# Moving the softmax scale from the probabilities to the product with V

## The chip, the cores and the metric

The kernel runs on the 8 cores of one Trainium2 chip, four graphs to a core, with no traffic between cores. The metric is the device time of the slowest core in microseconds (us); the figure of a kernel is the median of its runs.

## The reference, cut to what matters

Two graph layers come first (each: products with left, right and lin weights, a masked exponential attention, layer norm, relu), then an attention block with 12 heads of width 32 over 256 nodes, hidden width 384:

```python
x = x + gnn(relu(layernorm(x)), adj)          # 2 layers, fp32
h = relu(layernorm(x))
q, k, v = h @ Wq.T, h @ Wk.T, h @ Wv.T + bv    # 12 heads of 32
scores = einsum('bhqd,bhkd->bhqk', q, k) * 384 ** -0.5 + (adj + adj)
row_nonzero = any(scores != 0, axis=-1, keepdims=True)
p = nan_to_num(softmax(where(row_nonzero, scores, -inf), axis=-1))
out = einsum('bhqk,bkhd->bqhd', p, v).reshape(b, n, h)
x = x + out @ Wo.T + bo
```

## The kernel before

Each core works on four graphs, and every engine follows a fixed list of steps that interleaves them; a step is (graph, kind, indices), on TensorE with the number of the PSUM bank in front. The graph layers are the steps T, G, H, U, X; the attention is CT (transposed input), QK and V (projections), S (scores of one pair: two heads, one block of 128 queries), P (four 128x128 transposes of the pair's probabilities), O (probabilities times V for one chunk of four heads) and Y (output projection). Products in fp32 are made of three passes of split operands (hi, lo), for which ScalarE writes hi and VectorE, or GpSimd, the remainder lo. For each of the 12 pairs of a graph ScalarE takes the exponential and its row sum (EX), VectorE (A; for some pairs ScalarE) finds whether the row had a nonzero score, VectorE inverts the sum (R) and joins the two to a scale per row (RS), and GpSimd multiplies the pair of 128x512 probabilities by it (SC; ScalarE for five of the 48 pairs) before TensorE may transpose them. What sets the order around the change is the semaphore of that scaling: P waits for SC, O for the four P of its chunk, Y for the hi and lo parts of O. Graph 3 has head buffers of its own; graphs 0, 1 and 2 share one set.

Of the kernel before, what the change touches and what calls it, by code (L numbers as in the profile page):

```python
# [31 lines left out]
F32 = mybir.dt.float32  # L32
# [33 lines left out]
OUT_END = {("O", 2, 0): 2, ("O", 2, 1): 3, ("Y", 0, 1): 4, ("Y", 1, 1): 5}  # L66

# [165 lines left out]
    (2, "ldac"), (2, "stack", 1), (2, "stack", 2), (3, "stack", 0), (3, "ldac"), (1, "store"), (3, "stack", 1),  # L233
    (3, "stack", 2), (2, "store"), (3, "store", 0), (3, "store", 1),
)

BANK = {tuple(step): bank for bank, *step in TENSOR_ORDER}


def chunk_place(g, c):

    lane = next(lane for lane in HEAD_LANES if g in lane)
    return (lane.index(g) * KC + c) % CHUNK_BUFS
# [976 lines left out]
```

## Time and profile before

| what | value |
|---|---|
| median of 3 runs (lowest, highest) | 261.32 us (260.72, 261.37) |
| span of the profiled execution, slowest core / fastest core | 259.1 / 254.0 us |
| TensorE busy (matmul) | 234.3 us, 90%, 1744 matmuls |
| VectorE busy | 210.0 us, 81%, 640 instructions |
| ScalarE busy | 154.8 us, 60%, 454 instructions |
| GpSimd busy | 132.6 us, 51%, 173 instructions |

The profiled execution's own time was not taken apart from its span; the three timed runs stand beside it. Two lines of the page show the span in 40 equal slices, a digit for the busy share of each in tenths, and under it the TensorE clock that was granted, in tenths of full speed:

```profile
PE   0498697599999999999999999999999999995995
PEclk9999999599999999999999999999999999999799
```

A busy share is an average: the two ends of the span and its middle have different limits, so each has to be read by itself.

### The profile page before, as it was taken

Reading aid. Unit: us, or ns where it says so; the run is one execution under the profiler, and the core shown is the slowest. Engines: PE = TensorE matmul, PEld = TensorE weight load, DVE = VectorE, ACT = ScalarE, POOL = GpSimd, SP = SyncE. Lnnn points to the kernel's source line nnn. Section 1 sums busy time; section 2 is a strip of 40 time slices with the busy share of each in tenths; the row PEclk is TensorE's granted clock in tenths of the full one; section 3 lists DMA queues with packets and bytes.
Section 4 is the critical chain, followed back from the end, with each engine's and each line's share of the span. In section 5 each row is a group of like instructions: output and inputs, shape, how many; then the busy total and the mean of one; then the engine's idle time right before and its main releaser. Section 6 shows DMA issues by size and latency. Waiting matters only on the chain.

```text
span 259.1 us, 5300 instructions; the slowest of 8 cores (254.0 to 259.1 us)
## 1 busy us (share of the span) xinstructions
PE 234.3 (90%) x1744; PEld 220.3 (85%) x1744; DVE 210.0 (81%) x640; ACT 154.8 (60%) x454; POOL 132.6 (51%) x173
## 2 busy tenths in 40 slices
PE   0498697599999999999999999999999999995995
PEld 0388596599999999999999989988998888983784
DVE  2664857993879889977999898998899999999752
ACT  1634263313422414225636698897998999999770
POOL 2443446535932697309616235855256955466440
PEclk9999999599999999999999999999999999999799
DMA  6999991000310000006500134270246429314011
GB/s 165 306 307 275 313 324 72 4 0 1 123 41 1 3 0 1 3 6 217 173 32 1 46 119 139 67 222 4 88 138 204 164 96 317 134 46 164 0 63 62
DMA packets 19307, 28.78 MB, mean 111 GB/s; under 512 B 1360, under 2 KB 15696, under 8 KB 19152
## 3 DMA queue, kind: packets, MB, share of 16 engines
q1 hardware_dynamic: 19280, 28.45, 34.4%
q8 instruction: 14, 0.23, 0.3%
q14 instruction: 13, 0.11, 0.1%
HBM read 14.29 MB, written 1.57 MB: 61 GB/s over the span
## 4 chain that ended last, share of the span: by engine, by line
PE 71%; SPq 9%; DMA 9%; DVE 7%; issue 2%; POOL 1%; ACT 1%; DVEq 0%
PE ps_bank L1000 48%; DMA layers_b_mask<-in_adj_b 7%; PE ps_bank L1130 6%; PE ps_bank L1083 6%; SPq L468 5%; PE ps_bank L1119 4%; PE ps_bank L1151 2%; DMA heads_b_qk_stack<-heads_b_qk_parts 2%; PE ps_bank L1041 2%; PE ps_bank L1160 1%; SPq L489 1%; DVE layers_a_rstd L827 1%; DVE heads_a_neg_t L946 1%; DVE layers_a_z L833 1%; PE ps_bank L1090 1%
## 5 line engine op out<-in xcount | busy, mean ns | idle before, releaser
L653 POOL TENSOR_TENSOR heads_a_prob<-heads_a_prob,heads_a_row_sum 128x512 f32<-128x512 f32 x31 | 32.4, 1049 | 34.5 <-DVE heads_a_row_sum L968 34.2
L741 ACT ACTIVATE heads_a_prob<-heads_a_neg_t,heads_a_neg_max 128x256 f32<-128x256 f32 x72 | 35.9, 511 | 2.4 <-PE ps_bank L1130 2.2
L946 DVE CUSTOM_DVE_ANT_0 heads_a_neg_t<-ps_bank,heads_a_adj_c 128x256 f32<-128x256 f32 x72 | 27.2, 415 | 0.8 <-PE ps_bank L1119 0.7
L699 ACT ACTIVATE layers_a_g_hi<-ps_bank 128x512 fp32r<-128x512 f32 x18 | 10.7, 594 | 26.3 <-PE ps_bank L1000 26.3
L638 POOL TENSOR_TENSOR layers_a_h_lin_lo<-layers_a_z,layers_a_h_lin_hi 128x384 fp32r<-128x384 f32 x12 | 11.7, 981 | 19.9 <-ACT layers_a_h_lin_hi L713 19.9
L1130 PE MATMUL ps_bank<-always_ident,heads_a_prob 128*128 128x128 f32 x144 | 20.4, 274 | 0.2 <-POOL heads_a_prob L653 0.2
L773 ACT ACTIVATE heads_a_prob_t<-ps_bank 128x512 f32<-128x512 f32 x36 | 19.9, 595 | 0.0
L869 DVE TENSOR_TENSOR layers_a_g_lo<-ps_bank,layers_a_g_hi 128x512 fp32r<-128x512 f32 x18 | 12.4, 687 | 9.0 <-ACT layers_a_g_hi L699 8.9
L1000 PE MATMUL ps_bank<-layers_a_hT_hi,layers_a_hi_left 128*128 128x256 f32 x54 | 16.1, 298 | 3.5 <-POOL layers_a_lo_left L658 2.9
L1130 PEld LDWEIGHTS ps_bank<-always_ident,heads_a_prob 128*128 128x128 f32 x144 | 16.6, 140 | 1.6 <-issue 0.8
L653 POOL TENSOR_TENSOR heads_b_prob<-heads_b_prob,heads_b_row_sum 128x512 f32<-128x512 f32 x12 | 12.5, 1040 | 8.3 <-DVE heads_b_row_sum L968 8.0
L1000 PE MATMUL ps_bank<-layers_a_hT_hi,layers_a_hi_right 128*128 128x256 f32 x54 | 15.7, 290 | 0.0
L1000 PE MATMUL ps_bank<-layers_a_hT_lo,layers_a_hi_right 128*128 128x256 f32 x54 | 15.7, 290 | 0.0
L1000 PE MATMUL ps_bank<-layers_a_hT_hi,layers_a_lo_left 128*128 128x256 f32 x54 | 15.7, 290 | 0.0
L1000 PE MATMUL ps_bank<-layers_a_hT_lo,layers_a_hi_left 128*128 128x256 f32 x54 | 15.6, 290 | 0.0
L1000 PE MATMUL ps_bank<-layers_a_hT_hi,layers_a_lo_right 128*128 128x256 f32 x54 | 15.6, 288 | 0.0
L1000 PE MATMUL ps_bank<-layers_a_g_hi,layers_a_hT_hi 128*128 128x384 f32 x36 | 12.3, 341 | 3.2 <-DVE layers_a_z L883 2.3
L713 ACT ACTIVATE layers_a_h_lin_hi<-layers_a_z 128x384 fp32r<-128x384 f32 x12 | 6.1, 522 | 15.1 <-DVE layers_a_z L883 15.1
L954 DVE TENSOR_REDUCE heads_a_any_t<-heads_a_neg_t 128x2 f32<-128x512 f32 x22 | 14.8, 678 | 0.0
L741 ACT ACTIVATION_READ_ACCUMULATOR heads_a_prob<-heads_a_neg_t,heads_a_neg_max 128x1 f32 x72 | 14.5, 201 | 0.0
L1000 PEld LDWEIGHTS ps_bank<-layers_a_hT_hi,layers_a_hi_left 128*128 128x128 f32 x54 | 10.7, 198 | 4.1 <-issue 3.2
L1119 PE MATMUL ps_bank<-heads_a_qk_stack 128*128 128x256 f32 x72 | 13.5, 299 | 0.0
(260 smaller groups left out, 909.9 us busy)
## 6 DMA issues: line engine op xcount, KB each, us to landing
heads_a_qk_stack<-heads_a_qk_parts SPq DMA_DIRECT2D x36, 256.0 KB, 2.6
heads_b_qk_stack<-heads_b_qk_parts SPq DMA_DIRECT2D x12, 256.0 KB, 3.0
layers_a_x_in<-in_x SPq DMA_DIRECT2D x3, 384.0 KB, 3.8
layers_a_raw_left<-in_w SPq DMA_DIRECT2D x2, 576.0 KB, 9.3
layers_a_raw_right<-in_w SPq DMA_DIRECT2D x2, 576.0 KB, 11.2
layers_a_raw_lin<-in_w SPq DMA_DIRECT2D x2, 576.0 KB, 12.1
layers_a_mask<-in_adj_b SPq DMA_DIRECT2D x3, 384.0 KB, 3.2
always_residual<-in_x SPq DMA_DIRECT2D x3, 384.0 KB, 14.0
```

Of the source, the lines that this page charges most:

```text
L468: sp.dma_start(w_raw[WEIGHTS[k]][:, :, :].rearrange("p c h -> p (c h)"), w[k])\
L638: pool.tensor_tensor(gnn[g].h_lin_lo[:, s, :], gnn[g].h_lin[:, s, :], gnn[g].h_lin_hi[:, s, 0:H].bitcast(F32), ALU.subtract)\
L653: pool.tensor_tensor(pair, pair, scale, ALU.mult).then_inc(prob_ready["pool"].sem(g), 1)
L741: ins = act.activation(heads[g].prob[:, k % PROB_BUFS, i, :], heads[g].neg_t[:, k % 2, i, :], ACT.Exp, bias=heads[g].neg_max[:, col:col + ...
L773: act.activation(heads[g].prob_t[:, chunk_place(g, c), :, 2 * pr:2 * pr + 2, qb * P:(qb + 1) * P], banks[BANK[g, *step]][:, :].rearrange(" ...
L869: dve.tensor_tensor(gnn[g].g_lo[:, c, :], banks[BANK[g, *step]][:, :], gnn[g].g_hi[:, c, :].bitcast(F32), ALU.subtract).then_inc(gnn_free[ ...
L946: ins = dve.tensor_tensor_reduce(heads[g].neg_t[:, k % 2, i, :], banks[BANK[g, *step]][:, i * NODES:(i + 1) * NODES], heads[g].adj_c[:, qb ...
L954: dve.tensor_reduce(heads[g].any_t[:, 2 * k:2 * k + 2], heads[g].neg_t[:, k % 2, :, :], AX.X, ALU.max, apply_absolute_value=True).then_inc ...
L1000: ins = pe.matmul(dst, stationary(a, c), moving(b, c), start=i == 0, stop=i == len(terms) - 1)
L1083: ins = pe.matmul(tile[:, 0:cols], att_parts[a][:, j, col:col + P], lin_parts[b][:, j, 0:cols], start=i == 0, stop=i == len(terms) - 1)
L1119: ins = pe.matmul(tile[:, i * NODES:(i + 1) * NODES], heads[g].qk_stack[:, c % 2, head, 0, col:col + P], heads[g].qk_stack[:, c % 2, head, ...
L1130: ins = pe.transpose(tile[:, col:col + P], heads[g].prob[:, k % PROB_BUFS, i, b * P:(b + 1) * P], ident[:, :])
```

## The change

The probabilities are transposed as the exponential left them (P waits for EX), so SC is gone. R and RS are done once for the four pairs of a chunk. RS writes the scale of each row and head 32 times side by side (`scale`, 128x256), TensorE transposes it in a new step ST (two 128x128 transposes per chunk), ScalarE copies it to SBUF (OS), and VectorE multiplies the product with V by it (O, out of PSUM into `oT`). ScalarE then makes the hi part (OH) and GpSimd the lo part (OL) from SBUF, where VectorE made lo from PSUM before. A few semaphores of the layer norm are merged. The step orders of all engines and the banks of TensorE are new, and with them the order of the loads. In the new TensorE order graph 3 has its steps S and P among those of graph 2, and both Y of graph 2 stand between the last O and the first Y of graph 3. The list has (bank, graph, kind, indices).

```diff
@@ -64,6 +64,7 @@
 
 OUT = {("O", 0): 0, ("O", 1): 1, ("O", 2): 2, ("Y", 0): 3, ("Y", 1): 4}
 OUT_END = {("O", 2, 0): 2, ("O", 2, 1): 3, ("Y", 0, 1): 4, ("Y", 1, 1): 5}
+OUT_SPLIT = {("OL", 0): 0, ("OL", 1): 1, ("OL", 2): 2, ("OL", 2, 0): 2, ("OL", 2, 1): 3}
...
 TENSOR_ORDER = (
-    (0, 0, "T", 0, 0), (1, 0, "T", 0, 1), (1, 0, "G", 0, 0), (0, 0, "G", 0, 1), (1, 0, "G", 0, 2), (2, 1, "T", 0, 0),
-    (3, 0, "H", 0, 0), (0, 1, "T", 0, 1), (4, 0, "H", 0, 1), (2, 0, "U", 0, 0), (3, 0, "U", 0, 1), (0, 1, "G", 0, 0),
-    (3, 1, "G", 0, 1), (0, 0, "X", 0, 0), (2, 0, "X", 0, 1), (3, 1, "G", 0, 2), (0, 1, "H", 0, 0), (2, 1, "H", 0, 1),
-    (4, 0, "T", 1, 0), (1, 0, "T", 1, 1), (3, 1, "U", 0, 0), (4, 1, "U", 0, 1), (1, 0, "G", 1, 0), (2, 0, "G", 1, 1),
...
-    (4, 2, "P", 3), (6, 1, "Y", 1), (5, 2, "S", 8), (0, 2, "P", 4), (2, 2, "S", 9), (4, 2, "O", 0), (6, 2, "S", 10),
-    (1, 2, "P", 5), (5, 3, "QK", 1), (2, 2, "P", 6), (4, 2, "P", 7), (1, 2, "S", 11), (0, 3, "S", 0), (6, 3, "S", 1),
-    (2, 3, "S", 2), (7, 3, "V", 0), (5, 2, "P", 8), (0, 3, "V", 1), (1, 3, "QK", 2), (6, 3, "S", 3), (3, 2, "P", 9),
-    (2, 2, "P", 10), (5, 2, "O", 1), (6, 3, "P", 0), (4, 3, "S", 4), (7, 2, "P", 11), (3, 3, "P", 1), (0, 3, "S", 5),
-    (6, 3, "S", 6), (1, 3, "S", 7), (2, 3, "P", 2), (7, 2, "O", 2), (0, 3, "P", 3), (1, 3, "P", 4), (3, 3, "S", 8),
-    (6, 3, "S", 9), (2, 3, "S", 10), (4, 3, "P", 5), (5, 3, "S", 11), (0, 3, "P", 6), (7, 3, "O", 0), (1, 3, "P", 7),
-    (4, 2, "Y", 0), (0, 3, "P", 8), (5, 2, "Y", 1), (2, 3, "P", 9), (1, 3, "O", 1), (2, 3, "P", 10), (5, 3, "P", 11),
-    (0, 3, "O", 2, 0), (2, 3, "Y", 0, 0), (5, 3, "O", 2, 1), (2, 3, "Y", 0, 1), (0, 3, "Y", 1, 0), (0, 3, "Y", 1, 1),
+    (0, 0, "T", 0, 0), (1, 0, "T", 0, 1), (2, 0, "G", 0, 0), (3, 1, "T", 0, 0), (4, 0, "G", 0, 1), (5, 0, "G", 0, 2),
+    (6, 0, "H", 0, 0), (7, 1, "T", 0, 1), (0, 0, "H", 0, 1), (1, 0, "U", 0, 0), (3, 0, "U", 0, 1), (2, 1, "G", 0, 0),
+    (4, 1, "G", 0, 1), (5, 0, "X", 0, 0), (6, 0, "X", 0, 1), (0, 1, "G", 0, 2), (7, 2, "T", 0, 0), (1, 1, "H", 0, 0),
+    (3, 0, "T", 1, 0), (2, 2, "T", 0, 1), (4, 0, "T", 1, 1), (5, 1, "H", 0, 1), (6, 1, "U", 0, 0), (0, 1, "U", 0, 1),
...
+    (3, 3, "S", 5), (4, 2, "S", 10), (5, 3, "P", 2), (2, 3, "S", 6), (7, 3, "P", 3), (3, 1, "Y", 0), (0, 1, "Y", 1),
+    (5, 2, "S", 11), (4, 2, "P", 8), (1, 3, "S", 7), (7, 3, "P", 4), (6, 3, "P", 5), (2, 2, "O", 0), (1, 2, "ST", 0),
+    (7, 2, "P", 9), (6, 3, "P", 6), (5, 3, "S", 8), (1, 3, "P", 7), (3, 2, "P", 10), (4, 3, "S", 9), (6, 3, "O", 0),
+    (0, 2, "P", 11), (5, 3, "S", 10), (7, 3, "S", 11), (4, 3, "O", 1), (1, 2, "ST", 1), (1, 3, "P", 8), (2, 3, "P", 9),
+    (3, 2, "O", 1), (0, 2, "O", 2), (1, 3, "O", 2, 0), (5, 3, "ST", 0), (2, 2, "ST", 2), (7, 3, "P", 10),
+    (3, 3, "P", 11), (2, 3, "ST", 1), (7, 3, "O", 2, 1), (0, 3, "ST", 2), (3, 2, "Y", 0), (5, 2, "Y", 1),
+    (6, 3, "Y", 0, 0), (6, 3, "Y", 0, 1), (2, 3, "Y", 1, 0), (2, 3, "Y", 1, 1),
 )
...
 BANK = {tuple(step): bank for bank, *step in TENSOR_ORDER}
+
+
+def out_cols(step):
+
+    return slice(0, NODES) if len(step) == 2 else slice(step[2] * P, (step[2] + 1) * P)
+
+
+def out_end(step):
+
+    return OUT["O", step[1]] if len(step) == 2 else OUT_END["O", step[1], step[2]]
...
-            b.oT_hi, b.oT_lo = (arena.cut(n, KC, NODES, dt=F32R) for n in ("oT_hi", "oT_lo"))
+            b.scaleT = Arena(arena.name, arena.end).cut("scaleT", KC, NODES)
+            b.oT_hi = arena.cut("oT_hi", KC, NODES, dt=F32R)
+            b.oT = Arena(arena.name, arena.end).cut("oT", KC, NODES)
+            b.oT_lo = arena.cut("oT_lo", KC, NODES, dt=F32R)
...
-            b.inv_sum = b.row_scale = b.row_sum
+            b.inv_sum = b.row_sum
+            b.scale = arena.cut("scale", NB, HPC, D)
...
-        z_stats = by_layer("z_stats", 2 * NB)
+        z_stats = by_layer("z_stats", 3 * NB)
         z_std = by_layer("z_std", NB)
-        z_eps = by_layer("z_eps", NB)
-        z_den = by_layer("z_den", NB)
-        z_inv = by_layer("z_inv", NB)
+        z_inv = by_layer("z_inv", 2 * NB)
...
-        inv_ready = Count("inv_ready", PAIRS, HEAD_LANES)
-        scale_ready = Count("scale_ready", PAIRS, HEAD_LANES)
-        prob_ready = {engine: Count(f"prob_ready_{engine}", PAIRS, HEAD_LANES) for engine in ("act", "pool")}
+        inv_ready = Count("inv_ready", KC, HEAD_LANES)
+        scale_ready = Count("scale_ready", KC, HEAD_LANES)
+        scaleT_full = Count("scaleT_full", KC, HEAD_LANES)
+        scaleT_ready = Count("scaleT_ready", KC, HEAD_LANES)
         pT_full = Count("pT_full", PAIRS, HEAD_LANES)
         pT_free = Count("pT_free", PAIRS, HEAD_LANES)
         out_hi = Count("out_hi", KC, HEAD_LANES)
+        out_split = Count("out_split", KC, HEAD_LANES)
...
-                elif kind == "SC":
-
-                    k = step[1]
-                    pool.wait_ge(scale_ready.sem(g), scale_ready.at(g, k + 1))
-                    pair = heads[g].prob[:, k % PROB_BUFS, :, :]
-                    scale = heads[g].row_scale[:, 2 * k:2 * k + 2].unsqueeze(2).to_broadcast([P, 2, NODES])
-                    pool.tensor_tensor(pair, pair, scale, ALU.mult).then_inc(prob_ready["pool"].sem(g), 1)
+                elif kind == "OL":
+
+                    c, cols = step[1], out_cols(step)
+                    pool.wait_ge(out_hi.sem(g), out_hi.at(g, OUT_SPLIT[step] + 1))
+                    pool.tensor_tensor(heads[g].oT_lo[:, c, cols], heads[g].oT[:, c, cols],
+                                       heads[g].oT_hi[:, c, cols].bitcast(F32), ALU.subtract)\
+                        .then_inc(out_split.sem(g), 1)
...
-                elif kind == "SC":
-                    k = step[1]
-                    act.wait_ge(scale_ready.sem(g), scale_ready.at(g, k + 1))
-                    for i in range(2):
-                        col = 2 * k + i
-                        ins = act.activation(heads[g].prob[:, k % PROB_BUFS, i, :], heads[g].prob[:, k % PROB_BUFS, i, :], ACT.Copy,
-                                             scale=heads[g].row_scale[:, col:col + 1])
-                    ins.then_inc(prob_ready["act"].sem(g), 1)
...
-                elif kind == "O" and len(step) == 3:
-                    c, cols = step[1], slice(step[2] * P, (step[2] + 1) * P)
-                    act.wait_ge(out_full.sem(g), out_full.at(g, OUT_END[step] + 1))
-                    act.activation(heads[g].oT_hi[:, c, cols], banks[BANK[g, *step]][:, cols], ACT.Copy).then_inc(out_hi.sem(g), 1)
-                elif kind == "O":
+                elif kind == "OS":
                     c = step[1]
                     if c == 0 and out_full.due(g, 0):
 
                         act.wait_ge(out_full.sem(g), out_full.at(g, 0))
-                    act.wait_ge(out_full.sem(g), out_full.at(g, OUT[step] + 1))
-                    act.activation(heads[g].oT_hi[:, c, :], banks[BANK[g, *step]][:, 0:NODES], ACT.Copy)\
+                    act.wait_ge(scaleT_full.sem(g), scaleT_full.at(g, c + 1))
+                    act.activation(heads[g].scaleT[:, c, :], banks[BANK[g, "ST", c]][:, 0:NODES],
+                                   ACT.Copy).then_inc(scaleT_ready.sem(g), 1)
+                elif kind == "OH":
+                    c, cols = step[1], out_cols(step)
+                    act.wait_ge(out_free.sem(g), out_free.at(g, out_end(step) + 1))
+                    act.activation(heads[g].oT_hi[:, c, cols], heads[g].oT[:, c, cols], ACT.Copy)\
                         .then_inc(out_hi.sem(g), 1)
...
                 dve.bn_stats(gnn[g].stats[:, s, :], tile[:, 0:H]).then_inc(z_stats[l].sem(g), 1)
 
                 dve.tensor_scalar(gnn[g].eps_sum[:, s:s + 1], tile[:, H:H + 1], EPS_SUM, EPS_STD, ALU.add, ALU.mult)\
-                    .then_inc(z_eps[l].sem(g), 1)
-                dve.wait_ge(z_stats[l].sem(g), z_stats[l].at(g, 2 * s + 1))
+                    .then_inc(z_stats[l].sem(g), 1)
+                dve.wait_ge(z_stats[l].sem(g), z_stats[l].at(g, 3 * s + 1))
                 dve.bn_aggr(gnn[g].mean_var[:, s, :], gnn[g].stats[:, s, :]).then_inc(z_stats[l].sem(g), 1)
-                dve.wait_ge(z_stats[l].sem(g), z_stats[l].at(g, 2 * s + 2))
+                dve.wait_ge(z_stats[l].sem(g), z_stats[l].at(g, 3 * s + 3))
                 dve.scalar_tensor_tensor(out=gnn[g].z[:, s, :], in0=tile[:, 0:H], scalar=gnn[g].mean_var[:, s, 0:1],
                                          in1=ln_a[l], op0=ALU.subtract, op1=ALU.mult)\
                     .then_inc(gnn_free[l].sem(g), 1)
 
             def gnn_norm_finish(g, l, s):
                 dve.wait_ge(z_std[l].sem(g), z_std[l].at(g, s + 1))
-                dve.wait_ge(z_eps[l].sem(g), z_eps[l].at(g, s + 1))
                 dve.scalar_tensor_tensor(out=gnn[g].rstd[:, s:s + 1], in0=gnn[g].std[:, s:s + 1], scalar=(H / (H - 1.0)) ** 0.5,
-                                         in1=gnn[g].eps_sum[:, s:s + 1], op0=ALU.mult, op1=ALU.add).then_inc(z_den[l].sem(g), 1)
-                dve.wait_ge(z_den[l].sem(g), z_den[l].at(g, s + 1))
+                                         in1=gnn[g].eps_sum[:, s:s + 1], op0=ALU.mult, op1=ALU.add).then_inc(z_inv[l].sem(g), 1)
+                dve.wait_ge(z_inv[l].sem(g), z_inv[l].at(g, 2 * s + 1))
                 dve.reciprocal(gnn[g].rstd[:, s:s + 1], gnn[g].rstd[:, s:s + 1]).then_inc(z_inv[l].sem(g), 1)
-                dve.wait_ge(z_inv[l].sem(g), z_inv[l].at(g, s + 1))
+                dve.wait_ge(z_inv[l].sem(g), z_inv[l].at(g, 2 * s + 2))
...
                 elif kind == "R":
-                    k = step[1]
-                    cols = slice(2 * k, 2 * k + 2)
-                    dve.wait_ge(exp_ready.sem(g), exp_ready.at(g, k + 1))
+                    c = step[1]
+                    cols = slice(2 * PPC * c, 2 * PPC * (c + 1))
+                    dve.wait_ge(exp_ready.sem(g), exp_ready.at(g, PPC * (c + 1)))
                     dve.reciprocal(heads[g].inv_sum[:, cols], heads[g].row_sum[:, cols]).then_inc(inv_ready.sem(g), 1)
                 elif kind == "RS":
-                    k = step[1]
-                    cols = slice(2 * k, 2 * k + 2)
-                    engine, count = counted("A", g, k)
-                    dve.wait_ge(any_ready[engine].sem(g), count)
-                    dve.wait_ge(inv_ready.sem(g), inv_ready.at(g, k + 1))
-
-                    dve.scalar_tensor_tensor(out=heads[g].row_scale[:, cols], in0=heads[g].any_t[:, cols], scalar=0.0,
-                                             in1=heads[g].inv_sum[:, cols], op0=ALU.is_gt, op1=ALU.mult)\
+                    c = step[1]
+                    cols = slice(2 * PPC * c, 2 * PPC * (c + 1))
+                    for k in range(PPC * c, PPC * (c + 1)):
+                        engine, count = counted("A", g, k)
+                        dve.wait_ge(any_ready[engine].sem(g), count)
+                    dve.wait_ge(inv_ready.sem(g), inv_ready.at(g, c + 1))
+
+                    if scaleT_full.due(g, c):
+
+                        dve.wait_ge(scaleT_full.sem(g), scaleT_full.at(g, c))
+                    any_t, inv_sum = (t[:, cols].unsqueeze(2).to_broadcast([P, NB * HPC, D])
+                                      for t in (heads[g].any_t, heads[g].inv_sum))
+                    dve.scalar_tensor_tensor(out=heads[g].scale[:, :, :, :].rearrange("p s h d -> p (s h) d"), in0=any_t,
+                                             scalar=0.0, in1=inv_sum, op0=ALU.is_gt, op1=ALU.mult)\
                         .then_inc(scale_ready.sem(g), 1)
-                elif kind == "O" and len(step) == 3:
-                    c, cols = step[1], slice(step[2] * P, (step[2] + 1) * P)
-                    dve.wait_ge(out_hi.sem(g), out_hi.at(g, OUT_END[step] + 1))
-                    dve.tensor_tensor(heads[g].oT_lo[:, c, cols], banks[BANK[g, *step]][:, cols], heads[g].oT_hi[:, c, cols].bitcast(F32),
-                                      ALU.subtract).then_inc(out_free.sem(g), 1)
                 elif kind == "O":
-                    c = step[1]
-                    dve.wait_ge(out_hi.sem(g), out_hi.at(g, c + 1))
-                    dve.tensor_tensor(heads[g].oT_lo[:, c, :], banks[BANK[g, *step]][:, 0:NODES], heads[g].oT_hi[:, c, :].bitcast(F32),
-                                      ALU.subtract).then_inc(out_free.sem(g), 1)
+                    c, cols = step[1], out_cols(step)
+                    tile = banks[BANK[g, *step]]
+                    if c == 0 and out_full.due(g, 0):
+
+                        dve.wait_ge(out_full.sem(g), out_full.at(g, 0))
+                    dve.wait_ge(scaleT_ready.sem(g), scaleT_ready.at(g, c + 1))
+                    dve.wait_ge(out_full.sem(g), out_full.at(g, out_end(step) + 1))
+                    dve.tensor_tensor(heads[g].oT[:, c, cols], tile[:, cols],
+                                      heads[g].scaleT[:, c, cols], ALU.mult).then_inc(out_free.sem(g), 1)
...
+                elif kind == "ST":
+                    pe.wait_ge(scaleT_ready.sem(g), scaleT_ready.at(g, step[1] + 1))
...
                 elif kind == "P":
                     k = step[1]
-                    engine, count = counted("SC", g, k)
-                    pe.wait_ge(prob_ready[engine].sem(g), count)
+                    pe.wait_ge(exp_ready.sem(g), exp_ready.at(g, k + 1))
                     for b in range(NB):
                         for i in range(2):
                             col = (2 * b + i) * P
                             ins = pe.transpose(tile[:, col:col + P], heads[g].prob[:, k % PROB_BUFS, i, b * P:(b + 1) * P],
                                                ident[:, :])
                     ins.then_inc(pT_full.sem(g), 1)
-                elif kind == "O" and len(step) == 3:
-                    _, c, qb = step
-                    cols = slice(qb * P, (qb + 1) * P)
-                    pe.wait_ge(pT_free.sem(g), pT_free.at(g, PPC * c + 2 * (qb + 1)))
+                elif kind == "ST":
+                    c = step[1]
+                    pe.wait_ge(scale_ready.sem(g), scale_ready.at(g, c + 1))
+                    for qb in range(NB):
+                        ins = pe.transpose(tile[:, qb * P:(qb + 1) * P],
+                                           heads[g].scale[:, qb, :, :].rearrange("p h d -> p (h d)"), ident[:, :])
+                    ins.then_inc(scaleT_full.sem(g), 1)
+                elif kind == "O":
+                    c, cols = step[1], out_cols(step)
+                    if c == 0:
+                        pe.wait_ge(proj_free.sem(g), proj_free.at(g, PROJ["V", NB - 1] + 1))
+                    pe.wait_ge(pT_free.sem(g), pT_free.at(g, PPC * c + cols.stop // P * 2))
                     for b in range(NB):
                         for i in range(HPC):
                             head = HPC * c + i
                             ins = pe.matmul(tile[i * D:(i + 1) * D, cols], heads[g].v[:, b, head * D:(head + 1) * D],
                                             heads[g].prob_t[:, chunk_place(g, c), b, i, cols], start=b == 0, stop=b == NB - 1)
                     ins.then_inc(out_full.sem(g), 1)
-                elif kind == "O":
-                    c = step[1]
-                    if c == 0:
-                        pe.wait_ge(proj_free.sem(g), proj_free.at(g, PROJ["V", NB - 1] + 1))
-                    pe.wait_ge(pT_free.sem(g), pT_free.at(g, PPC * (c + 1)))
-                    for b in range(NB):
-                        for i in range(HPC):
-                            head = HPC * c + i
-                            ins = pe.matmul(tile[i * D:(i + 1) * D, 0:NODES], heads[g].v[:, b, head * D:(head + 1) * D],
-                                            heads[g].prob_t[:, chunk_place(g, c), b, i, :], start=b == 0, stop=b == NB - 1)
-                    ins.then_inc(out_full.sem(g), 1)
                 elif kind == "Y" and len(step) == 3:
                     _, s, part = step
-                    pe.wait_ge(out_free.sem(g), out_free.at(g, OUT_END["O", 2, s] + 1 if part else KC - 1))
+                    pe.wait_ge(out_split.sem(g), out_split.at(g, OUT_SPLIT["OL", 2, s] + 1 if part else KC - 1))
                     chunks = [KC - 1] if part else list(range(KC - 1))
                     terms = [(k, a, b) for k in chunks for a, b in ((0, 0), (0, 1), (1, 0))]
                     for i, (k, a, b) in enumerate(terms):
@@ -1165,7 +1165,7 @@
                     s = step[1]
                     if first and s == 0:
                         pe.wait_ge(weight_split[WEIGHTS.index("o")], 1)
-                    pe.wait_ge(out_free.sem(g), out_free.at(g, KC))
+                    pe.wait_ge(out_split.sem(g), out_split.at(g, KC))
                     product(tile[:, 0:H], lambda a, k: oT[a][:, k, s * P:(s + 1) * P],
                             lambda b, k: wt[b]["o"][:, k, :]).then_inc(out_full.sem(g), 1)
 
```

## Rows read from the trace of the kernel before

**Rows 1.** Busy time by engine in three stretches (from:to, length, per engine, PEclk, DMA):

```profile
39.00:52.00 13.00, 8.50 (x44) 8.16 (x44) 10.93 (x16) 4.50 (x7) 8.19 (x9) 0.78 0.09 35
...
182.00:208.00 26.00, 26.00 (x227) 23.74 (x225) 24.57 (x98) 24.41 (x86) 15.32 (x17) 1.00 0.44 148
...
234.00:247.00 13.00, 9.72 (x76) 7.35 (x77) 11.41 (x55) 11.42 (x39) 7.52 (x8) 0.87 0.24 82
```

**Rows 2.** Instructions by line and shape, 65 to 247 us, graphs on shared head buffers:

```profile
L653 POOL TENSOR_TENSOR heads_a_prob<-heads_a_prob,heads_a_row_sum 128x512 f32<-128x512 f32 x31 | 32.4, 1049 | 34.5 <-DVE heads_a_row_sum L968 34.2
...
L968 DVE SCALAR_TENSOR_TENSOR heads_a_row_sum<-heads_a_any_t,heads_a_row_sum 128x2 f32<-128x2 f32 x36 | 8.5, 239 | 0.6
...
L960 DVE RECIPROCAL heads_a_row_sum<-heads_a_row_sum 128x2 f32<-128x2 f32 x36 | 5.4, 157 | 0.8 <-ACT heads_a_prob L741 0.8
```

**Rows 3.** Timeline from 237 us: start, duration, engine, line, what, count:

```profile
237.18 0.38 ACT L786 ACTIVATE heads_a_oT_hi<-ps_bank 128x256 fp32r<-128x256 f32 x1
...
244.72 0.42 PEld L1130 LDWEIGHTS ps_bank<-always_ident,heads_b_prob 128*128 128x128 f32 x4 [0.41 <-ACT heads_b_prob_t L773]
```

More of the change, by code:

```diff
@@ L83 @@
 TENSOR_ORDER = (
[37 rows of a table removed]
[39 rows of a table added]
 )
 SCALAR_ORDER = (
[33 rows of a table removed]
[34 rows of a table added]
 )
 VECTOR_ORDER = (
[47 rows of a table removed]
[37 rows of a table added]
 )
 GPSIMD_ORDER = (
[6 rows of a table removed]
-    (0, "CNORM"), (3, "LNXp"), (3, "LNXb"), (0, "ACC"), (2, "X", 0, 0), (2, "X", 0, 1), (1, "HL", 1, 0),
[12 rows of a table removed]
+    (0, "LNXp"), (0, "LNXb"), (0, "W", 1), (1, "LNXp"), (1, "LNXb"), (0, "W", 2), (0, "MASK"), (0, "HL", 0, 0),
[14 rows of a table added]
 )
 SYNC_ORDER = (
-    (0, "ldx"), (0, "W", 0), (0, "W", 1), (0, "W", 2), (0, "ldan"), (1, "ldx"), (0, "W", 3), (0, "ldres"),
-    (1, "ldres"), (0, "ldat"), (0, "W", 4), (0, "W", 5), (0, "W", 8), (0, "VEC", 0), (0, "W", 6), (0, "ldac"),
-    (0, "VEC", 1), (0, "W", 7), (1, "ldat"), (0, "W", 9), (1, "ldan"), (2, "ldres"), (2, "ldx"), (2, "ldan"),
-    (3, "ldx"), (2, "ldat"), (0, "stack", 0), (3, "ldan"), (0, "stack", 1), (3, "ldat"), (0, "stack", 2),
-    (1, "stack", 0), (1, "ldac"), (1, "stack", 1), (3, "ldres"), (1, "stack", 2), (0, "store"), (2, "stack", 0),
-    (2, "ldac"), (2, "stack", 1), (2, "stack", 2), (3, "stack", 0), (3, "ldac"), (1, "store"), (3, "stack", 1),
-    (3, "stack", 2), (2, "store"), (3, "store", 0), (3, "store", 1),
+    (0, "ldx"), (0, "W", 0), (0, "W", 1), (1, "ldx"), (0, "W", 2), (0, "ldat"), (2, "ldx"), (0, "ldan"), (0, "VEC", 0),
+    (0, "W", 5), (0, "W", 7), (0, "VEC", 1), (0, "W", 4), (0, "W", 9), (0, "W", 3), (0, "ldres"), (0, "ldac"),
+    (1, "ldan"), (3, "ldx"), (1, "ldres"), (0, "W", 8), (0, "W", 6), (1, "ldat"), (2, "ldat"), (2, "ldan"),
+    (0, "stack", 0), (2, "ldres"), (0, "stack", 1), (3, "ldat"), (3, "ldan"), (0, "stack", 2), (1, "stack", 0),
+    (1, "ldac"), (1, "stack", 1), (3, "ldres"), (1, "stack", 2), (2, "stack", 0), (2, "ldac"), (2, "stack", 1),
+    (0, "store"), (3, "ldac"), (3, "stack", 0), (2, "stack", 2), (3, "stack", 1), (3, "stack", 2), (1, "store"),
+    (2, "store"), (3, "store", 0), (3, "store", 1),
 )
 BANK = {tuple(step): bank for bank, *step in TENSOR_ORDER}
+def out_cols(step):
+    return slice(0, NODES) if len(step) == 2 else slice(step[2] * P, (step[2] + 1) * P)
+def out_end(step):
+    return OUT["O", step[1]] if len(step) == 2 else OUT_END["O", step[1], step[2]]
 def chunk_place(g, c):
@@ L643, in run @@
                     _, l, s = step
-                    pool.wait_ge(z_stats[l].sem(g), z_stats[l].at(g, 2 * s + 2))
+                    pool.wait_ge(z_stats[l].sem(g), z_stats[l].at(g, 3 * s + 3))
                     pool.tensor_tensor(gnn[g].std[:, s:s + 1], gnn[g].mean_var[:, s, 1:2], power[:, 0, 0:1], ALU.pow)\
                         .then_inc(z_std[l].sem(g), 1)
-                elif kind == "SC":
-                    k = step[1]
-                    pool.wait_ge(scale_ready.sem(g), scale_ready.at(g, k + 1))
-                    pair = heads[g].prob[:, k % PROB_BUFS, :, :]
-                    scale = heads[g].row_scale[:, 2 * k:2 * k + 2].unsqueeze(2).to_broadcast([P, 2, NODES])
-                    pool.tensor_tensor(pair, pair, scale, ALU.mult).then_inc(prob_ready["pool"].sem(g), 1)
+                elif kind == "OL":
[4 more added lines that the diff above has]
+                        .then_inc(out_split.sem(g), 1)
                 elif kind == "W":
```

236 rows, old and new, of tables (GPSIMD_ORDER, SCALAR_ORDER, TENSOR_ORDER, VECTOR_ORDER) are left out of this document.

## The prediction

> Where the change acts, TensorE is the bound: from 182 to 208 us it is busy for the whole stretch at full clock, and VectorE and ScalarE stand at 24.6 and 24.4 of 26 us beside it [rows 1]. GpSimd isn't the limit there, so the scaling it loses, 1.05 us a pair, gives back almost nothing in the middle; it only shortens the way from exponential to transpose [rows 2].
>
> What is added on the bound is ST: 24 more 128x128 transposes. Four weight loads of such transposes take 0.42 us [rows 3], 0.105 us each, so 24 cost 2.5 us. ScalarE gains twelve copies of about 0.38 us, 4.6 us [rows 3], and loses ten scalings of one head each, which I estimate at the same size or a little more: no net change. VectorE loses 36 R at 0.157 us and most of 48 RS at 0.239 us against 12 larger ones, which I estimate at 0.4 us: some 12 us less [rows 2].
>
> The gain is at the end. Between 234 and 247 us TensorE is busy for only 9.7 of 13 us, at a clock of 0.87, while VectorE and ScalarE work through graph 3's softmax at 11.4 of 13 us each [rows 1]. There 3.3 us of idle time and about 1.7 us of clock (13 x 0.13) are to be had, because graph 3's pairs now run among graph 2's, each pair needs one hop less through VectorE and GpSimd, and both Y of graph 2 fill the last waits. I take 4.5 us of these 5. The first transition between layers (39 to 52 us, 8.5 of 13 us busy, clock 0.78 [rows 1]) is reordered too; I put it at 0.5 us gained, with 2 us of doubt either way.
>
> Sum: 261.3 + 2.5 - 4.5 - 0.5 = 258.8 us.
>
> The strongest way to the other side: ScalarE, at 94% from 182 us on with no less work, paces the softmax as before, the new order leaves the end where it was, and the 2.5 us of transposes stay, which gives 263.8 us.
>
> I predict 258.8 us, with a range of 254.5 to 263.0 us; the chance of faster by over 0.3% is 0.67, of within 0.3% 0.12, of slower 0.21.

## The result and the profile after

The changed kernel takes 255.3 us (median; 254.4 to 258.8) against 261.2 us before. The ratio is 0.976, with a 95% interval of 0.973 to 0.979: 2.4% faster, 6.3 us; it leaves out the execution of 258.8 us, in which cores of one die showed a lower clock and longer spans than the others, and the other three have a median of 254.9 us. The forecast was 258.8 us, a gain of 2.5 us; the time is inside the range (254.5 to 263.0), the gain is two and a half times the forecast one. The profiled execution took 254.4 us, with a span of 252.6 us on the slowest core.

The two lines of the page, busy share of TensorE and granted clock in 40 slices:

```profile
PE   0499999999999999999899999999999998997985
...
PEclk9999999999999999999999999999999999999999
```

Before, slices 4 to 8 read 8, 6, 9, 7, 5, and the clock of slice 8 was 5 tenths. Now the row is full from the third to the nineteenth slice and the clock stays at full. At the end, where the gain was expected, the busy digits are hardly better than before, though the clock no longer drops.

The first and the last stretch of [rows 1] (from:to, length, busy time of PE, PEld, DVE, ACT, POOL, clock, DMA):

```profile
39.00:52.00 13.00, 13.00 (x96) 12.89 (x95) 8.53 (x16) 5.87 (x11) 7.18 (x8) 1.00 0.53 174
...
234.00:247.00 13.00, 11.79 (x132) 8.98 (x131) 9.24 (x27) 8.77 (x27) 4.42 (x6) 1.00 0.01 2
```

From 39 to 52 us TensorE is now busy throughout, at full clock, with 96 matmuls in place of 44. Groups by line and shape, 65 to 247 us, that answer to [rows 2]: GpSimd's OL, and RS of a chunk on VectorE.

```profile
L655 POOL TENSOR_TENSOR heads_a_oT_lo<-heads_a_oT,heads_a_oT_hi 128x256 fp32r<-128x256 f32 x9 | 6.9, 768 | 42.0 <-ACT heads_a_oT_hi L783 42.0
...
L970 DVE SCALAR_TENSOR_TENSOR heads_a_scale<-heads_a_any_t,heads_a_row_sum 128x256 f32<-128x256 f32 x9 | 5.1, 562 | 0.0
```

GpSimd has nine operations of 0.77 us there in place of 31 of 1.05, and VectorE's total over the span falls from 210.0 to 188.7 us; RS takes 0.56 us a chunk, I had estimated 0.4. In the timeline, a copy OS takes 0.39 us and two weight loads of one ST take 0.20 us, as estimated from [rows 3]. Who TensorE waited for (in total us, times, longest us), before:

```profile
PE ps_bank L1041 <- DVE layers_a_x_in L854: 7.2, 1, 7.2
PE ps_bank L1041 <- DVE layers_a_z L833: 4.5, 1, 4.5
PE ps_bank L1000 <- POOL layers_a_lo_left L658: 2.9, 1, 2.9
PE ps_bank L1000 <- DVE layers_a_z L883: 2.3, 1, 2.3
```

and after:

```profile
PE ps_bank L1045 <- POOL layers_a_x_in L602: 8.0, 1, 8.0
PE ps_bank L1123 <- DMA heads_b_qk_stack<-heads_b_qk_parts: 2.5, 2, 1.6
PE ps_bank L1002 <- DVE layers_a_hT_lo L803: 1.9, 1, 1.9
PE ps_bank L1123 <- DMA heads_a_qk_stack<-heads_a_qk_parts: 1.5, 2, 1.1
...
PE ps_bank L1002 <- POOL layers_a_lo_right L662: 0.6, 1, 0.6
```

The first row of each is the wait for the first input at the launch. Before, 9.7 us of the waits lie in the graph layers behind the first transposes (4.5 + 2.9 + 2.3), 11.2 us with two shorter ones; after, 2.5 us (1.9 + 0.6), 2.9 with a shorter one. But the score matmuls now wait 4.0 us for the stacked q and k parts, where they waited 1.1 us before. Busy time up to 52 us, before and then after (columns as above):

```profile
0.00:52.00 52.00, 33.59 (x202) 32.03 (x203) 32.50 (x53) 21.73 (x31) 23.40 (x36) 0.94 0.73 220
```

```profile
0.00:52.00 52.00, 41.55 (x272) 40.67 (x273) 26.77 (x58) 19.04 (x31) 26.74 (x44) 1.00 0.75 220
```

TensorE is busy for 8 us more by then, at a clock of 1.00 in place of 0.94, and has done 272 matmuls in place of 202. How much the start gained in all is read from the first score matmul. The score matmuls of graphs 0 to 2, with the shortest, median and longest time in ns, and the first and last start, before and then after:

```profile
L1119 PE MATMUL ps_bank<-heads_a_qk_stack x72: 277/283/387, 121.5 to 222.6; 128*128 128x256 f32 x72
```

```profile
L1123 PE MATMUL ps_bank<-heads_a_qk_stack x72: 278/282/387, 113.7 to 225.0; 128*128 128x256 f32 x72
```

The first starts 7.8 us earlier (over the eight cores the medians are 120.1 and 112.4 us, 7.7 us apart), and one V product of nine matmuls, 1.6 us, now stands ahead of it that stood behind it before, so the start gained about 9.3 us. The waits add up to the same: on the two cores shown, 8.3 us less waiting in the graph layers (11.2 against 2.9), 0.8 us more at the launch, and 1.9 us of clock (worked out below). As the whole kernel gained only 6.3 us, the rest of it became slower. The last start says nothing of that: in the new order 14 more steps of graph 3 stand ahead of graph 2's last scores.

### The profile page after: what moved, and what is told of

The parts are those of the page before. It is cut to its first block, busy times and chain, and to the rows that moved or that the text cites. A ratio compares the mean times of both kernels' runs of the same rounds, so it can differ in the third digit from the quotient of the medians.

```text
span 252.6 us, 5240 instructions; the slowest of 8 cores (249.7 to 252.6 us)
## 1 busy us (share of the span) xinstructions
PE 233.4 (92%) x1768; PEld 221.4 (88%) x1768; DVE 188.7 (75%) x564; ACT 153.1 (61%) x452; POOL 103.4 (41%) x148
## 4 chain that ended last, share of the span: by engine, by line
PE 69%; DMA 11%; DVE 8%; SPq 4%; ACT 3%; issue 2%; POOL 1%; DVEq 0%; ACTq 0%
PE ps_bank L1002 48%; PE ps_bank L1087 6%; PE ps_bank L1133 5%; SPq L523 4%; DMA heads_a_qk_stack<-heads_a_qk_parts 4%; PE ps_bank L1123 4%; DMA layers_a_raw_right<-in_w 3%; DMA heads_b_qk_stack<-heads_b_qk_parts 3%; PE ps_bank L1151 2%; PE ps_bank L1045 2%; DVE heads_a_neg_t L942 1%; PE ps_bank L1160 1%; POOL layers_a_lo_right L662 1%; PE ps_bank L1094 1%; ACT heads_b_prob L745 1%
## 5 line engine op out<-in xcount | busy, mean ns | idle before, releaser
L655 POOL TENSOR_TENSOR heads_a_oT_lo<-heads_a_oT,heads_a_oT_hi 128x256 fp32r<-128x256 f32 x9 | 6.9, 768 | 42.0 <-ACT heads_a_oT_hi L783 42.0
L1133 PE MATMUL ps_bank<-always_ident,heads_a_prob 128*128 128x128 f32 x144 | 21.7, 273 | 0.0
L769 ACT ACTIVATE heads_a_prob_t<-ps_bank 128x512 f32<-128x512 f32 x36 | 20.5, 594 | 1.5 <-PE ps_bank L1133 1.3
L1002 PE MATMUL ps_bank<-layers_a_hT_hi,layers_a_hi_left 128*128 128x256 f32 x54 | 16.7, 310 | 1.9 <-DVE layers_a_hT_lo L803 1.9
L1123 PE MATMUL ps_bank<-heads_a_qk_stack 128*128 128x256 f32 x72 | 14.4, 299 | 1.6 <-DMA heads_a_qk_stack<-heads_a_qk_parts 1.5
L708 ACT ACTIVATE layers_a_att<-layers_a_att 128x256 f32<-128x256 f32 x12 | 5.1, 422 | 15.8 <-DVE layers_a_att L890 15.8
L630 POOL TENSOR_TENSOR layers_a_att<-layers_a_att,layers_a_adj_tr 128x256 f32<-128x256 f32 x12 | 8.9, 742 | 11.7 <-ACT layers_a_att L708 11.6
L1123 PEld LDWEIGHTS ps_bank<-heads_a_qk_stack 128*128 128x128 f32 x72 | 10.7, 190 | 3.1 <-issue 3.1
```

The costliest lines, as they stand in the source:

```text
L769: act.activation(heads[g].prob_t[:, chunk_place(g, c), :, 2 * pr:2 * pr + 2, qb * P:(qb + 1) * P], banks[BANK[g, *step]][:, :].rearrange(" ...
L1002: ins = pe.matmul(dst, stationary(a, c), moving(b, c), start=i == 0, stop=i == len(terms) - 1)
L1123: ins = pe.matmul(tile[:, i * NODES:(i + 1) * NODES], heads[g].qk_stack[:, c % 2, head, 0, col:col + P], heads[g].qk_stack[:, c % 2, head, ...
L1133: ins = pe.transpose(tile[:, col:col + P], heads[g].prob[:, k % PROB_BUFS, i, b * P:(b + 1) * P], ident[:, :])
```

## What held the start back in the kernel before

GpSimd from 38 us on, before (start, duration, engine, line, what, and in brackets the idle time ahead and its releaser):

```profile
38.02 0.55 POOL L645 TENSOR_TENSOR layers_a_std<-layers_a_mean_var,always_power 128x1 f32<-128x1 f32 x1 [2.29 <-DVE layers_a_mean_var L818]
40.86 0.29 POOL L572 TENSOR_SCALAR_AFFINE_SELECT layers_b_mask<-layers_b_mask 128x128 f32<-128x128 f32 x1 [2.29 <-DMA layers_b_mask<-in_adj_b]
...
41.86 0.56 POOL L645 TENSOR_TENSOR layers_a_std<-layers_a_mean_var,always_power 128x1 f32<-128x1 f32 x1
42.39 2.63 POOL L658 TENSOR_TENSOR always_lo_q<-always_raw_q,always_hi_q 128x1152 fp32r<-128x1152 f32 x1
44.98 2.61 POOL L658 TENSOR_TENSOR always_lo_k<-always_raw_k,always_hi_k 128x1152 fp32r<-128x1152 f32 x1
```

VectorE in the same time:

```profile
39.85 0.15 DVE L827 SCALAR_TENSOR_TENSOR layers_a_rstd<-layers_a_std,layers_a_eps_sum 128x1 f32<-128x1 f32 x1
...
40.23 0.62 DVE L833 SCALAR_TENSOR_TENSOR layers_a_z<-layers_a_z,layers_a_rstd,always_vecs 128x384 f32<-128x384 f32 x1
42.45 2.58 DVE L827 SCALAR_TENSOR_TENSOR layers_a_rstd<-layers_a_std,layers_a_eps_sum 128x1 f32<-128x1 f32 x1 [1.60 <-POOL layers_a_std L645]
45.07 0.16 DVE L830 RECIPROCAL layers_a_rstd<-layers_a_rstd 128x1 f32<-128x1 f32 x1
45.57 2.44 DVE L833 SCALAR_TENSOR_TENSOR layers_a_z<-layers_a_z,layers_a_rstd,always_vecs 128x384 f32<-128x384 f32 x1 [0.33 <-DVE layers_a_rstd L830]
```

L645 is the standard deviation of a block of graph 0 (step X), L572 the first of the four operations that build the mask of graph 1 (MASK), L658 the split of a weight into hi and lo (W). The second L645 had its input from about 39.3 us on (the VectorE step that makes it is done then), but it stood behind MASK in GpSimd's list, and MASK waited for its load until 40.86 us. It ran at 41.86 us. Then the two steps of VectorE that make z from it took 2.58 and 2.44 us where the same steps of the block ahead took 0.15 and 0.62 us. They run while GpSimd splits the weights: L827 starts at 42.45 and ends at 45.03 us, the first split runs from 42.39 to 45.02 us; L833 starts at 45.57 and ends at 48.01 us, the second split runs from 44.98 to 47.59 us. The transpose of z on TensorE started at 48.15 us.

In the changed kernel both L649 (the same step) stand ahead of MASK, and the next split comes behind z:

```profile
35.59 0.56 POOL L649 TENSOR_TENSOR layers_a_std<-layers_a_mean_var,always_power 128x1 f32<-128x1 f32 x1 [0.46 <-DVE layers_a_mean_var L815]
36.93 0.56 POOL L649 TENSOR_TENSOR layers_a_std<-layers_a_mean_var,always_power 128x1 f32<-128x1 f32 x1 [0.78 <-DVE layers_a_mean_var L815]
39.49 3.06 POOL L662 TENSOR_TENSOR layers_a_lo_left<-layers_a_raw_left,layers_a_hi_left 128x1152 fp32r<-128x1152 f32 x1 [2.01 <-ACT layers_a_hi_left L687]
```

TensorE's wait for z is gone on this core. Theory A: the change is faster because of these orders at the first transition between the layers, not because of the softmax scale. Its rival, theory B, which the prediction followed: the gain comes from the softmax path and the end.

## The experiments

The first four experiments ran on one chip, beside the kernel before (261.2 us), the last two on another, where it takes 262.7 us; so ratios are compared.

### Two neighbours swapped in the kernel before

```diff
 GPSIMD_ORDER = (
-    ..., (0, "X", 0, 0), (1, "MASK"), (0, "X", 0, 1), (0, "W", 6), ...
+    ..., (0, "X", 0, 0), (0, "X", 0, 1), (1, "MASK"), (0, "W", 6), ...
```

> The kernel before with two neighbours swapped in GpSimd's list: the standard deviation of graph 0's second block (X 0 1) goes ahead of the mask of graph 1 (MASK), whose load lands only at 40.8 us. Nothing of the softmax is changed. Theory A (the change gained its time at the first transition between layers, by order alone): the wait for that block's z (4.5 us) goes, the transpose starts at about 41.5 us in place of 48.2, and the clock stays at full through 42 to 54 us; 254 to 257 us. Theory B (the gain comes from the scale moved off the probabilities and from the end of the kernel): within 1 us of the kernel before, 260.2 to 262.2 us.

Measured: 255.8 us, ratio 0.978 (0.974 to 0.982). This one swap gives 5.7 us, nearly what the whole change gives, and it is all there by the first score matmul, which starts at 114.2 us (median of the cores) in place of 120.1. GpSimd and VectorE of this kernel:

```profile
40.46 0.56 POOL L650 TENSOR_TENSOR layers_a_std<-layers_a_mean_var,always_power 128x1 f32<-128x1 f32 x1 [0.79 <-DVE layers_a_mean_var L823]
41.13 0.29 POOL L577 TENSOR_SCALAR_AFFINE_SELECT layers_b_mask<-layers_b_mask 128x128 f32<-128x128 f32 x1
...
42.45 2.67 POOL L663 TENSOR_TENSOR always_lo_q<-always_raw_q,always_hi_q 128x1152 fp32r<-128x1152 f32 x1
45.08 2.99 POOL L663 TENSOR_TENSOR always_lo_k<-always_raw_k,always_hi_k 128x1152 fp32r<-128x1152 f32 x1
```

```profile
42.77 2.76 DVE L838 SCALAR_TENSOR_TENSOR layers_a_z<-layers_a_z,layers_a_rstd,always_vecs 128x384 f32<-128x384 f32 x1 [0.33 <-DVE layers_a_rstd L835]
45.46 0.68 DVE L874 TENSOR_TENSOR layers_b_g_lo<-ps_bank,layers_b_g_hi 128x512 fp32r<-128x512 f32 x1
```

The standard deviation starts at 40.46 us and no longer waits for the mask. The second z (L838) was still caught by the split of a weight, 2.76 us, so the transpose was not as early as expected; but TensorE's wait for z is 0.9 us in place of 4.5. The transpose of z, and the first matmul of graph 0's next layer behind it, before and then here:

```profile
48.15 0.87 PE L1041 MATMUL ps_bank<-always_ident,layers_a_z 128*128 128x128 f32 x3 [4.50 <-DVE layers_a_z L833]
...
53.91 0.28 PE L1000 MATMUL ps_bank<-layers_a_hT_hi,layers_a_hi_left 128*128 128x256 f32 x1
```

```profile
45.68 0.52 PE L1046 MATMUL ps_bank<-always_ident,layers_a_z 128*128 128x128 f32 x3 [0.94 <-DVE layers_a_z L838]
...
49.51 0.28 PE L1005 MATMUL ps_bank<-layers_a_hT_hi,layers_a_hi_left 128*128 128x256 f32 x1
```

The windows around it, before and then here (columns as in [rows 1]):

```profile
42.00:46.00 4.00, 1.65 (x11) 1.38 (x9) 3.18 (x3) 0.49 (x1) 4.00 (x3) 1.00 0.01 3
46.00:50.00 4.00, 1.85 (x7) 1.78 (x8) 4.00 (x6) 0.88 (x3) 1.59 (x1) 0.52 0.01 2
50.00:54.00 4.00, 4.00 (x17) 4.00 (x16) 4.00 (x3) 1.48 (x3) 2.50 (x2) 0.62 0.01 4
```

```profile
42.00:46.00 4.00, 3.06 (x20) 2.79 (x18) 3.64 (x5) 1.44 (x2) 4.00 (x4) 1.00 0.02 6
46.00:50.00 4.00, 3.92 (x25) 3.75 (x24) 4.00 (x7) 2.38 (x4) 4.00 (x2) 1.00 0.02 4
50.00:54.00 4.00, 4.00 (x36) 4.00 (x35) 3.93 (x9) 0.90 (x2) 3.08 (x5) 1.00 0.00 0
```

Before, TensorE stood idle for 4.5 us in a row, until 48.15 us, and from 46 to 54 us the granted clock averages 0.52 and 0.62, which means nearly all of the first 4 us and about three quarters of the second at the lower of its two levels, 1.2 GHz; here it is 1.00 and the same 12 us hold 81 matmuls in place of 35. The Trainium skill, in "TensorE: Matmul & The Clock Gate" (Part 1), says that the array falls back to 1.2 GHz when it has been idle; the rows agree. For 2.15 us of that time TensorE was still idle, and a low clock costs nothing then. What it cost is read from the same work in both traces, from the transpose of z to the matmul behind it: 5.76 us before (48.15 to 53.91) and 3.83 us here (45.68 to 49.51), 1.9 us more. So the wait of 4.5 us cost itself and 1.9 us of clock. The swap takes 3.6 us off the wait and gives these 1.9 us back, 5.5 us in all, as measured.

### The weight splits moved away in the kernel before

```diff
 GPSIMD_ORDER = (
-    ..., (1, "MASK"), (0, "X", 0, 1), (0, "W", 6), (0, "W", 7), ..., (1, "X", 0, 1), (2, "MASK"), ...
+    ..., (1, "MASK"), (0, "X", 0, 1), ..., (1, "X", 0, 1), (0, "W", 6), (0, "W", 7), (2, "MASK"), ...
```

> The kernel before with GpSimd's splits of the q and k weights (two of 2.6 us, from 42.4 to 47.6 us) moved behind them to just ahead of the mask of graph 2; MASK stays ahead of the standard deviation. Theory A, with its second part (VectorE's two steps on z took 2.6 and 2.4 us in place of 0.15 and 0.62 because the splits ran on GpSimd at the same time): the two take their usual time, the transpose starts near 43.6 us in place of 48.2, 256 to 259 us. If the splits have no part in it, the two steps stay at 2.6 and 2.4 us wherever the splits are, or the time stays at 261. Theory B: 260.2 to 262.2 us.

Measured: 257.9 us, ratio 0.986 (0.981 to 0.991), as A expected. GpSimd has nothing under way from 43.08 to 46.17 us, while VectorE makes z, and VectorE's two steps take their usual time:

```profile
43.11 0.16 DVE L833 SCALAR_TENSOR_TENSOR layers_a_rstd<-layers_a_std,layers_a_eps_sum 128x1 f32<-128x1 f32 x1 [1.84 <-POOL layers_a_std L651]
...
43.80 0.62 DVE L839 SCALAR_TENSOR_TENSOR layers_a_z<-layers_a_z,layers_a_rstd,always_vecs 128x384 f32<-128x384 f32 x1 [0.33 <-DVE layers_a_rstd L836]
```

0.16 and 0.62 us in place of 2.58 and 2.44. So the splits did stretch them, though the engines share no data in them. The reciprocal between them (45.07 us, one input) took 0.16 us in the kernel before with a split running, and in the kernel with the two neighbours swapped the subtraction that reads PSUM and SBUF (L874, 45.46 us) took its usual 0.68 with the second split running from 45.08 us on. The Trainium skill, in "SBUF — State Buffer" (SBUF: two separate sides), says that a VectorE operation with two inputs in SBUF and a GpSimd operation that reads SBUF exclude each other for the whole instruction. The trace agrees: L827 and L833, both with two inputs from SBUF, are the stretched ones, and they end 0.01 and 0.4 us behind the end of a split.

The splits do the same in their new place, to the same two steps of graph 1's layer norm (L839 takes 2.73 us, L833 2.02), and behind these TensorE has a wait of 1.7 us, found on all eight cores, where the kernel before has none:

```profile
66.27 2.68 POOL L664 TENSOR_TENSOR always_lo_q<-always_raw_q,always_hi_q 128x1152 fp32r<-128x1152 f32 x1
```

```profile
66.64 2.73 DVE L839 SCALAR_TENSOR_TENSOR layers_b_z<-layers_b_z,layers_b_rstd,always_vecs 128x384 f32<-128x384 f32 x1
```

```profile
74.66 0.45 PE L1006 MATMUL ps_bank<-layers_a_hi_lin,layers_a_hT_hi 128*128 128x384 f32 x1 [1.72 <-DVE layers_b_hT_lo L812]
```

That takes a part of the gain back: this kernel gains less than the one with the swap, though its wait for z is shorter, 0.5 us against 0.9.

### The scale moved, in the old order

The code of the change in the step orders of the kernel before, the new steps put in near the old ones:

```diff
-    (g, "SC", k), (g, "R", k), (g, "RS", k)      # 12 pairs of each graph
+    (g, "R", c), (g, "RS", c)                    # 3 chunks, where R and RS of pair 4c + 3 stood or near it
+    (bank, g, "ST", c), (g, "OS", c), (g, "OH", c), (g, "OL", c)
```

> The scale moved to the product with V as in the change, but in the step orders and banks of the kernel before: SC, and R and RS of single pairs, taken out, and the new steps R, RS, ST, OS, OH and OL put in near where the old ones stood; load order, graph layers, P, S and Y as before. Theory A: the 24 transposes cost 2.5 us on the bound and the shorter way at the end gives back 1 us or so: 261.5 to 264 us. Theory B: 257 to 259.5 us.

Measured: 267.5 us, ratio 1.023 (1.019 to 1.026): 6.0 us slower than the kernel before, and slower than both theories said. TensorE is busy 2.2 us more (236.5 against 234.3), and it has waits on the new way that the kernel before does not have:

```profile
PE ps_bank L1146 <- DVE heads_a_scale L976: 1.4, 1, 1.4
...
PE ps_bank L1129 <- ACT heads_a_scaleT L784: 1.1, 1, 1.1
PE ps_bank L1146 <- DVE heads_b_scale L976: 1.1, 2, 0.6
PE ps_bank L1008 <- POOL heads_a_oT_lo L661: 1.0, 2, 0.6
```

They sum to 4.6 us: ST waits for RS, a later tenant of its bank (S or another step) for OS, Y for OL. With the 2.2 us that is 6.8 us; two waits for GpSimd's scaling, 0.8 and 0.2 us before, are gone, which leaves 5.8 us for 6.0 measured. Other waits differ by core, so this sum is rough. Some of these waits belong to where I put the steps and not to the idea.

### The scale moved and the two neighbours swapped

The kernel just above, with the swap of the two neighbours.

> The last one and the swap of the first one together. Theory A: the two add up, so the time is that of the swap alone plus what the scale alone adds, 255 to 259 us, and near the changed kernel's 255.3. Theory B: no faster than the scale alone.

Measured: 262.5 us, ratio 1.004 (1.001 to 1.007). The swap takes 4.8 us off (1.023 to 1.004), as against 5.7 without the scale change. The parts nearly add up, but 262.5 us is clearly above the changed kernel's 255.3 and above the 255 to 259 that I expected, because the scale alone had cost more.

### The changed kernel with the old start

```diff
 # every engine's list: [steps of the start] + [steps behind it]; TensorE's cut is behind its 70th step
-    start of the change + rest of the change
+    start of before     + rest of the change
```

> The changed kernel with its start undone: on every engine the steps up to TensorE's 70th (all of graphs 0 and 1 in the graph layers, graph 2 up to its last U; the loads up to the first stack) stand in the order and banks of the kernel before, MASK of graph 1 ahead of X 0 1 again; the scale at the product with V and the order of everything behind are those of the change (the banks of 22 steps right behind the seam are other ones, so that the halves fit). Theory A (the gain is the start's): by 52 us the changed kernel had done 7 us more of TensorE's work than the kernel before, and 3 us of clock come on top, so this kernel loses 8 to 10 us against the change: 262 to 266 us, at or above the kernel before. Theory B (softmax and end gave the gain): it keeps it, 254 to 258 us.

Measured: 267.1 us, ratio 1.019 (1.015 to 1.023), against 0.976 for the change. Undoing the start costs 4.3%, 11 us, a little more than A said. The first score matmul starts at 123.4 us (median of the cores) against 112.4 in the changed kernel, the same 11.0 us. That is 1.7 us later than the start of the kernel before would give (120.1 and 1.6 for the V product), so the 11 us overstate the start by some 1.7. TensorE waits for z again, here for 6.2 us (medians of the cores 5.6, and 4.9 in the kernel before).

B falls: with all of the new softmax path and the new end, this kernel is 1.9% slower than the kernel before.

### The changed kernel without the scale

```diff
-    (g, "R", c), (g, "RS", c), (bank, g, "ST", c), (g, "OS", c)
-    dve.tensor_tensor(heads[g].oT[:, c, cols], tile[:, cols], heads[g].scaleT[:, c, cols], ALU.mult)
+    dve.tensor_scalar(heads[g].oT[:, c, cols], tile[:, cols], 1.0, None, ALU.mult)
```

> The changed kernel with the softmax scale left out of the computation: R, RS, ST and OS are gone, and O copies the product with V in place of multiplying it; all else in the same order. It measures what the scaling by rows costs where the change has laid its steps out. If it is the 24 transposes on the bound alone, 0.105 us each: 2.5 us less than the changed kernel, 252.3 to 253.3 us. If the waits on the way of the scale (RS to ST to OS to O) cost as much as they did when the scale stood alone in the old order (6.3 us in all): 248.5 to 250 us.

Measured: 252.3 us, ratio 0.963 (0.958 to 0.969), against 0.976. The scaling costs 1.2%, 3.2 us, in the changed kernel; with the two intervals taken together in quadrature it is 1.5 to 5.0 us. The point lies just above the 2.5 us of the transposes, and the whole interval below the 6.0 us of the old order, so at least a part of the waits that the old order showed is gone here.

## Why the gain was right in direction and wrong in size and place

The main cause of the measured gain is the order of steps ahead of the first score matmul, which starts at 112.4 us in place of 120.1 (medians of the cores), above all on GpSimd at the first transition between layers. With only the standard deviation of graph 0's second block (part of its layer norm) put ahead of the mask of graph 1 in GpSimd's list, the kernel before takes 255.8 us in place of 261.2 (ratio 0.978), and with only the start of the change undone the changed kernel takes 267.1 us, ratio 1.019 against 0.976. The moved softmax scale is no gain. That the time still came out within the forecast range was luck in part: a gain of 4.5 us forecast for the end did not come, and one of about 9 us at the start, forecast at 0.5, did.

- **TensorE is the bound in the middle, and 24 more transposes cost 2.5 us there.** Held. Leaving the scaling out of the changed kernel gives 252.3 us, ratio 0.963 against 0.976: 3.2 us (1.5 to 5.0) for transposes and what hangs on them. What I left out is that the scale also needs places: the same scheme put into the old order costs 6.0 us (267.5 us, ratio 1.023), 4.6 of it in new waits by the trace.
- **GpSimd's lost scalings give almost nothing back, as it was not the limit.** Held. GpSimd's busy time falls from 132.6 to 103.4 us and VectorE's from 210.0 to 188.7 us (I had said 12 us for VectorE's scaling steps; it has 21 less in all), and the kernel with all that and the old start is 1.9% slower than before.
- **The end gives 4.5 us, through graph 3 among graph 2, one hop less and both Y of graph 2 as filler.** This step failed. The kernel with the old start and the new rest holds just this and the transposes: I would have given it 261.3 + 2.5 - 4.5 = 259.3 us, and it took 267.1 (against 262.7 for the kernel before on the same chip), by the ratio 4.9 us more than the kernel before where I would have said 2.0 less. Of the 4.9 us 1.7 arise ahead of the first score matmul and 3.2 are the scaling, so the rest of the new order gives nothing; that is rough, a difference of ratios and starts, and 29 steps around the seam had other banks. The trace of the changed kernel shows that idle time moved. Between 234 us and the end TensorE was idle for 6.3 us before. In the changed kernel it is idle for 3.0 us from 182 to 234 us, where it was idle for 0.2, and 4.2 us behind. Part of it are waits for the stacked q and k parts (4.0 us in place of 1.1), 2.5 us of them for graph 3's; why these land late was not followed up. The 1.7 us of clock that I counted at the end had a narrower base than I took: in the profiled execution of the kernel before only three of the eight cores, the slowest among them, had a lower clock there, and in that of the changed kernel none.
- **The first transition gives 0.5 us, with 2 us of doubt.** This step failed most. With the whole start undone the changed kernel loses 4.3%, 11 us (by ratios); in the two traces the start is 9.3 us shorter for the same work. I had the window with 8.5 of 13 us busy and a clock of 0.78 in front of me, 4.5 us of idle time and, as the swap of the two neighbours showed, 1.9 us of lost clock, and gave it 0.5 us without a reason. I didn't follow what ended the wait. The same trace says it: TensorE waited for z, the normalized block, z for a 0.56 us operation of GpSimd, and that one stood in line behind a mask whose load landed at 40.86 us; then two weight splits on GpSimd stretched VectorE's next two steps from 0.15 and 0.62 to 2.58 and 2.44 us.
- **The strongest way to the other side, ScalarE paces the softmax and the transposes stay, 263.8 us.** The half about the softmax came out: from 182 to 234 us ScalarE is as busy after as before, 49.0 and 49.2 of 52 us, and the transposes' cost stayed. It did not decide the time, since the start gave more than this cost.
- **Sum.** Forecast -2.5 us: +2.5 -4.5 -0.5. Measured -6.3 us: by the kernel with the start undone -11.2 for the start and +4.9 for everything behind it, which with the 1.7 us that this kernel's start is too slow becomes -9.5 and +3.2; by the traces alone (median spans of the cores, 251.1 against 256.5 us) -9.3 and +3.9. The scaling is +3.2 of what lies behind.

Of the start's 9.3 us (11.2 by the kernel with the start undone) the swap of two neighbours alone gives 5.7: the wait for z is 3.6 us shorter (0.9 in place of 4.5), and 1.9 us of clock come back. Moving the two weight splits away gives 3.7 us by itself (257.9 us, ratio 0.986), less than the swap; in their new place they stretch the same steps of graph 1, and a wait of 1.7 us appears behind. Both together were not run, and the new order of the loads, the layer norms on GpSimd and the weight splits shared out anew were not taken one by one, so what the rest comes from is open.

## What to carry to other kernels

When a change comes with new step orders, price the orders as a change of their own: take every window where the bound engine is idle, and follow the wait back through the in-order queues to what ended it, before giving it a number. A short operation on a lightly used engine can hold the critical chain if it stands behind something that waits for a load; here putting it first delayed the other by 0.3 us and gained 5.7. And a wait that drops TensorE's clock costs more than its length, here 6.4 us for 4.5. To price the clock, compare the same matmuls at both levels: a low clock while the engine is idle costs nothing.

## What the runs showed of the hardware

- VectorE operations with two inputs in SBUF did not finish while a 2.6 us GpSimd subtraction of 128x1152 was under way: a 128x1 step took 2.58 us in place of 0.15, a 128x384 one 2.44 in place of 0.62, and both went back to 0.16 and 0.62 when the GpSimd operation was moved away; in its new place the same steps of another graph took 2.02 and 2.73 us. A reciprocal with one input and a subtraction with one input in PSUM were not touched. It went the other way too: in the changed kernel a mask step of GpSimd took 1.41 us in place of 0.29 (43.48 to 44.89 us), with a two-input VectorE operation under way from 43.37 to 44.75 us. So a large elementwise operation on a GpSimd that is busy for only half of the span isn't free for VectorE.
- TensorE stood idle from 43.65 to 48.15 us, and its granted clock averaged 1.00 from 42 to 46 us, 0.52 from 46 to 50 us and 0.62 from 50 to 54 us; with the wait cut to 0.9 us it stayed at 1.00. The low clock made the same matmuls take 1.9 us more.
